# Four-layer graph network: scores of heads 2 and 3 made inside the encoder, and degree additions at other places between the masks

### What is the reference?

```python
h = jnp.maximum(_layernorm(x, axis=-1), 0.0)
x = x + _L0_gnn_ref(h, adj, adj, ...)         # masked exp attention, gates
h = jnp.maximum(_layernorm(x, axis=-1), 0.0)
x = x + _L1_gnn_ref(h, adj, adj, ...)
...
def _L1_gnn_ref(X, local_pattern, ...):       # 4 heads of 64 features
    Xw = jnp.einsum('hnd,hde->hne', Xh, W)
    f1 = jnp.einsum('hnd,hd->hn', Xw, V[:, 0, :, 0])   # "score row" of a head
    f2 = jnp.einsum('hnd,hd->hn', Xw, V[:, 1, :, 0])   # "source scores"
    sig = jax.nn.sigmoid(f1[:, :, None] + f2[:, None, :])
    att = masked_softmax(adj * sig)
    Xa = jnp.einsum('hij,hjd->hid', att, Xw)
...
deg = jnp.maximum((adj != 0).astype(jnp.float32).sum(-1), 1.0)   # used by layer 2
```

### What does the change do?

Layer 0's tail now transposes only the features of heads 0 and 1 of a pass, makes the score row ahead of the source scores, and makes source scores for these heads alone. The features of heads 2 and 3 are transposed in three groups between the encoder's first sets, copied by VectorE, and their source scores are made after set 2. The rows of heads 2 and 3 are made after sets 3 and 4 (before: 1 and 2). VectorE's list of masks, copies, degree additions and scalings is put in another order. The early tanh/exp pieces and the normalization in ScalarE's tail change places too.

```diff
@@ ScalarE
             def copy_pass(p):
                 a, b = PASSES[p]
                 act.wait_ge(t1_mm, p + 1)
-                for f in range(F):
-                    act.activation(ht[:, f * NP + a * P:f * NP + b * P], ps[:, 6 + f, 0:(b - a) * P],
-                                   ACT.Copy).then_inc(t1_copied, 1)
+                act.activation(ht[:, a * P:b * P], ps[:, 6, 0:(b - a) * P], ACT.Copy).then_inc(t1_copied, 1)
...
-            act.wait_ge(f2_copied, 2)
+            act.wait_ge(f2_copied, 1)
             act.wait_ge(frow_ready, 2)
             early(0, 0)
             mix_tanh(2)
             early(2, 0)
             early(4, 0)
-            early(6, 0)
             norm_apply(1, groups=(2,))
             copy_pass(2)
             mix_tanh(3)
+            act.wait_ge(f2_copied, 2)
+            early(6, 0)
             copy_frow0(2)
             act.wait_ge(frow_ready, 3)
             early(0, 1)
+            norm_apply(1, groups=(3,))
             early(2, 1)
-            norm_apply(1, groups=(3,))
             copy_pass(3)
...
+                if hd >= 2:
+                    act.wait_ge(f2b_copied, 1)
@@ VectorE
+            def rest_copy(q):
+                a, b = 4 * q * P, min(4 * q + 4, T) * P
+                dve.wait_ge(rest_mm, q + 1)
+                dve.tensor_copy(ht[:, NP + a:NP + b], ps[:, 6 + q % 2, 0:b - a]).then_inc(rest_copied, 1)
+
+            def rest_f2():
+                dve.wait_ge(f2b_mm, 1)
+                dve.tensor_scalar(f2[:, 2 * T:4 * T].rearrange("p (h t) -> p t h", t=T),
+                                  ps[:, 7, 0:T * H].rearrange("p (t h k) -> p t h k", h=2, k=2)[:, :, :, 1],
+                                  0.5, None, ALU.mult).then_inc(f2b_copied, 1)
...
             dve.wait_ge(frow_ready, NPS)
-            enc_masks(0, 0, 2)
+            enc_masks(0, 0, 1)
+            rest_copy(0)
+            rest_copy(1)
+            enc_masks(0, 1, 2)
+            rest_copy(2)
+            enc_masks(0, 2, 3)
+            rest_f2()
             add_degrees(1)
-            enc_masks(0, 2, 3)
-            copy_frow(2)
+            add_degrees(2)
             enc_masks(0, 3, 4)
-            add_degrees(2)
-            copy_frow(3)
-            enc_masks(0, 4, 5)
             add_degrees(3)
             add_degrees(4)
+            copy_frow(2)
+            enc_masks(0, 4, 5)
+            copy_frow(3)
+            add_degrees(5)
             enc_masks(0, 5, 6)
             mask_range(2 * T, 2 * T + 2)
             copy_pair()
             mask_range(2 * T + 2, set_end(1, 0))
+            add_degrees(6)
             enc_masks(1, 1, 2)
-            add_degrees(5)
+            add_degrees(7)
             invert(0, 0)
             invert(0, 1)
             enc_masks(1, 2, 3)
-            add_degrees(6)
+            add_degrees(8)
+            add_degrees(9)
             invert(0, 2)
             keep(0)
-            enc_masks(1, 3, 4)
-            add_degrees(7)
+            mask_range(set_end(1, 2), set_end(1, 2) + 2)
+            add_degrees(10)
+            mask_range(set_end(1, 2) + 2, set_end(1, 3))
             keep(1)
             keep(2)
             mask_range(set_end(1, 3), set_end(1, 3) + 2)
-            add_degrees(8)
-            mask_range(set_end(1, 3) + 2, set_end(1, 4))
-            add_degrees(9)
-            add_degrees(10)
             scale(0, 0)
+            mask_range(set_end(1, 3) + 2, set_end(1, 3) + 3)
             scale(0, 1)
+            mask_range(set_end(1, 3) + 3, set_end(1, 4))
             enc_masks(1, 5, 6)
             scale(0, 2)
@@ TensorE
-                for f in range(F):
-                    for t in range(a, b):
-                        last = pe.transpose(ps[:, 6 + f, (t - a) * P:(t - a + 1) * P],
-                                            h[:, t * D + f * P:t * D + (f + 1) * P], ident[:, :])
+                for t in range(a, b):
+                    last = pe.transpose(ps[:, 6, (t - a) * P:(t - a + 1) * P], h[:, t * D:t * D + P], ident[:, :])
                 last.then_inc(t1_mm, 1)
 
             def pass_scores(p):
                 a, b = PASSES[p]
                 c, w = pass_cols(p)
-                pe.wait_ge(t1_copied, F * (p + 1))
+                pe.wait_ge(t1_copied, p + 1)
+                pe.matmul(ps[:, 7, 0:w], cb[:, 0:P], ht[:, c:c + w], start=True, stop=True).then_inc(f1_mm, 1)
                 for t in range(a, b):
-                    last = node_product(ps[:, 6, (t - a) * 2 * H:(t - a + 1) * 2 * H], ht, t,
-                                        lambda f: c1[:, f * 32:(f + 1) * 32], 2 * H)
+                    last = pe.matmul(ps[:, 6, (t - a) * H:(t - a + 1) * H], ht[:, t * P:(t + 1) * P], c1[:, 0:H],
+                                     start=True, stop=True)
                 last.then_inc(f2_mm, 1)
-                pe.matmul(ps[:, 7, 0:w], cb[:, 0:P], ht[:, c:c + w], start=True, stop=True).then_inc(f1_mm, 1)
+
+            def transpose_rest(q):
+                if q < 2:
+                    pe.wait_ge(f2_copied, NPS)
+                    pe.wait_ge(frow_ready, NPS)
+                else:
+                    pe.wait_ge(rest_copied, q - 1)
+                for t in range(4 * q, min(4 * q + 4, T)):
+                    last = pe.transpose(ps[:, 6 + q % 2, (t - 4 * q) * P:(t - 4 * q + 1) * P],
+                                        h[:, t * D + P:t * D + 2 * P], ident[:, :])
+                last.then_inc(rest_mm, 1)
+
+            def rest_scores():
+                pe.wait_ge(rest_copied, ER)
+                for t in range(T):
+                    last = pe.matmul(ps[:, 7, t * H:(t + 1) * H], ht[:, NP + t * P:NP + (t + 1) * P], c1[:, 32 + H:32 + 2 * H],
+                                     start=True, stop=True)
+                last.then_inc(f2b_mm, 1)
...
             enc_set(0, 0)
+            transpose_rest(0)
+            transpose_rest(1)
             enc_set(0, 1)
+            transpose_rest(2)
+            enc_set(0, 2)
+            rest_scores()
+            enc_set(0, 3)
             make_frow(2)
-            enc_set(0, 2)
+            enc_set(0, 4)
             make_frow(3)
-            for g in range(3, len(SETS)):
-                enc_set(0, g)
+            enc_set(0, 5)
             enc_set(1, 0)
             gather_sums(0, 0)
             gather_sums(0, 1)
```

More of the change, by code:

```diff
@@ L164, in gnn_stack @@
         deg_added, deg_mm = sem("degrees_added"), sem("degrees_mm")
+        rest_mm, rest_copied, f2b_mm, f2b_copied = (
+            sem("rest_transposed"), sem("rest_copied"), sem("f2_rest_mm"), sem("f2_rest_copied"))
         frow1_mm, frow1_ready, early_tanh = sem("frow1_mm"), sem("frow1_ready"), sem("early_tanh")
@@ L911, in copy_f2 @@
                 dve.wait_ge(f2_mm, p + 1)
-                dve.tensor_scalar(f2[:, :].rearrange("p (h t) -> p t h", t=T)[:, a:b],
-                                  ps[:, 6, 0:(b - a) * 2 * H].rearrange("p (t h k) -> p t h k", h=H, k=2)[:, :, :, 1],
+                dve.tensor_scalar(f2[:, 0:2 * T].rearrange("p (h t) -> p t h", t=T)[:, a:b],
+                                  ps[:, 6, 0:(b - a) * H].rearrange("p (t h k) -> p t h k", h=2, k=2)[:, :, :, 1],
                                   0.5, None, ALU.mult).then_inc(f2_copied, 1)
+            def rest_copy(q):
[7 more added lines that the diff above has]
+                                  0.5, None, ALU.mult).then_inc(f2b_copied, 1)
             dve.wait_ge(cast_act, 1)
@@ L1543, in misc @@
                 else:
-                    pe.wait_ge(f2_copied, NPS)
-                    pe.wait_ge(frow_ready, NPS)
+                    pe.wait_ge(f2b_copied, 1)
                 return 6 + u % 2
```

### Where does the old version spend its time?

How to read it: one execution, slowest core, us unless ns; L and a number is a source line. 1 busy time by engine, 2 the same in 40 slices (tenths; PEclk the granted TensorE clock), 3 DMA queues, 4 the chain that set the end, 5 groups by cost and what they waited for, 6 DMA issues and landing times.

```text
span 522.2 us, 6844 instructions
## 1 busy us (share of the span) xinstructions
PE 472.0 (90%) x2529; PEld 283.1 (54%) x2529; DVE 344.0 (66%) x728; ACT 294.9 (56%) x400; POOL 23.7 (5%) x53
## 2 busy tenths in 40 slices
PE   3999999998696997999889999995899988999995
PEld 2845788885232332333453433374357866767784
DVE  6767379845486878889889674578556765362442
ACT  4772073657899999996589769180612332212221
POOL 3000001000000000000000000001201210000000
PEclk9999999999698998999998999998799999999999
DMA  8950000000143442543614888200000000000001
GB/s 299 412 178 0 1 2 0 2 0 0 52 196 128 204 171 106 215 161 161 209 57 142 300 299 308 71 1 0 1 1 1 0 0 1 2 30 1 30 1 46
DMA packets 15658, 49.49 MB, mean 95 GB/s; under 512 B 2370, under 2 KB 7436, under 8 KB 15628
## 3 DMA queue, kind: packets, MB, share of 16 engines
q1 hardware_dynamic: 15628, 49.09, 25.1%
HBM read 29.64 MB, written 19.44 MB: 94 GB/s over the span
## 4 chain that ended last, share of the span: by engine, by line
PE 68%; DVE 14%; ACT 9%; issue 5%; DMA 1%; POOL 1%; DVEq 0%; ACTq 0%; SPq 0%; POOLq 0%
PE ps L1728 10%; PE ps L1862 9%; PE ps L1437 8%; PE ps L1383 7%; PE ps L1602 7%; PE ps L1848 6%; PE ps L1412 5%; PE ps L1613 4%; PE ps L1772 4%; ACT sb_h L452 2%; ACT sb_shared L601 1%; ACT sb_tt L592 1%; ACT sb_ring L527 1%; DVE sb_ga L1150 1%; DVE sb_bnst L1065 1%
## 5 line engine op out<-in xcount | busy, mean ns | idle before, releaser
L1602 PE MATMUL ps<-sb_ring,sb_h 128*64 128x512 f32 x132 | 59.4, 586 | 6.4 <-DVE sb_rinv L1026 3.5
L1862 PE MATMUL ps<-sb_shared,sb_ring 128*128 128x257 f32 (+1 forms) x242 | 59.7, 383 | 2.3 <-DVE sb_ring L1277 2.3
L1602 PE MATMUL ps<-sb_shared,sb_h 128*64 128x512 f32 x132 | 58.1, 579 | 0.9 <-DVE sb_shared L1005 0.9
L705 ACT ACTIVATE sb_ring<-ps 128x384 f32<-128x384 f32 (+1 forms) x44 | 19.9, 452 | 64.9 <-PE ps L1848 64.9
L592 ACT ACTIVATE sb_tt<-sb_frow,sb_f 128x1356 f32<-128x1356 f32 x40 | 56.4, 1411 | 0.0
L1728 PE MATMUL ps<-sb_shared,sb_h 128*64 128x512 f32 x132 | 52.3, 553 | 1.5 <-DMA sb_shared<-spill 1.4
L1728 PE MATMUL ps<-sb_ring,sb_h 128*64 128x512 f32 x132 | 52.4, 553 | 0.0
L1277 DVE SCALAR_TENSOR_TENSOR sb_ring<-sb_adj_t,sb_epsv,sb_ring 128x384 f32<-128x384 f16 (+1 forms) x44 | 24.7, 569 | 41.7 <-ACT sb_ring L705 41.7
L1862 PEld LDWEIGHTS ps<-sb_shared,sb_ring 128*128 128x128 f32 (+1 forms) x242 | 43.0, 186 | 10.3 <-issue 2.9
L452 ACT ACTIVATE sb_h<-sb_x,sb_nmr,sb_rstd 128x256 f32<-128x256 f32 x44 | 23.5, 588 | 43.2 <-POOL sb_nmr L409 43.2
L1848 PE MATMUL ps<-sb_shared 128*128 128x384 f16 (+1 forms) x264 | 44.1, 307 | 1.2 <-ACT sb_shared L697 1.2
(11 more groups left out here) (202 smaller groups left out, 870.9 us busy)
## 6 DMA issues: line engine op xcount, KB each, us to landing
spill<-sb_ring SPq DMA_DIRECT2D x22, 678.0 KB, 3.1
sb_shared<-spill SPq DMA_DIRECT2D x22, 678.0 KB, 4.8
sb_ring<-in_adj_t SPq DMA_DIRECT2D x4, 678.0 KB, 9.1
spill<-sb_shared SPq DMA_DIRECT2D x4, 678.0 KB, 3.5
sb_ring<-spill SPq DMA_DIRECT2D x4, 678.0 KB, 5.8
sb_tt<-in_adj_t SPq DMA_DIRECT2D x3, 678.0 KB, 13.6
sb_rinv<-in_adj_t SPq DMA_DIRECT2D x2, 678.0 KB, 16.5
sb_gb<-in_adj_t SPq DMA_DIRECT2D x2, 678.0 KB, 18.6
```

Source lines behind the costliest of these rows:

```text
L1602: pe.matmul(ps[b * DH:(b + 1) * DH, c, 0:w], h[:, j * D + hd * DH:j * D + (hd + 1) * DH], enc_slot(n)[:, a:a + w], start=start, stop=stop)
L1862: last = pe.matmul(ps[0:rows_, pass_banks(p) + k, 0:D + 1], ring[:, j * SW + k * P:j * SW + k * P + rows_], h3[:, j * H0:j * H0 + D + 1], ...
```

### How long did it take before?

| | |
|---|---|
| median of 3 runs | 525.41 us (523.61 to 526.76) |
| profiled execution | 524.12 us, span 522.2 us, mean TensorE clock 0.966 |
| busy | PE 472.0 us (90%), DVE 344.0 (66%), ACT 294.9 (56%) |
| 124 to 141 us (end of layer 0's tail) | PE 10.75, DVE 7.03, ACT 11.39 of 17.00 us, granted clock 0.72 |
| 141 to 167 us (first encoder tiles) | PE 20.80, DVE 19.08, ACT 25.84 of 26.00 us, clock 0.89 |
| 167 to 215 us | PE 44.55, DVE 39.66, ACT 48.00 of 48.00 us, clock 0.94 |
| 215 to 240 us | PE 25.00, DVE 20.90, ACT 25.00 of 25.00 us, clock 1.00 |

### Faster or slower?

Slower: a run takes 3.7% more time than it did.

The changed kernel takes 544.95 us (median of 4 runs, 542.58 to 546.43) against 525.14 us before in the same comparison: ratio 1.0371, 95% interval 1.0344 to 1.0399, so 19.8 us slower (by the medians). The profiled execution took 545.83 us with a span of 543.9 us, 21.7 us more than before.

The account below looks back on a forecast made before the run. The prediction took ScalarE, stalled by head 3's late row, to set the pace to the encoder's last exp: 525.4 + 14 (stall) + 1 (clock) - 2 (end of masks), given as 538.5 us, range 531.0 to 545.0.

Parts of the forecast that it names:

- The turns: Encoder, heads 0 and 1: five VectorE reads directly behind masks make VectorE and TensorE alternate; end near 212 us instead of 196.9.
- a round: Encoder, read to read: two masks (3.0 us), two pairs (7.4), copies and additions (1 to 3.5), low-clock restart; 12.5 to 15 us.
- the price of the low clock: Encoder: after a gap TensorE restarts at the low clock, first products taking 3.97 us instead of 2.43.
- which tile a row belonged to: Encoder, ScalarE: the tanh at 193.80 us was taken as tile 23's, expected at about 207 to 209, stalling ScalarE some 14 us.
- 1 (clock): Term of the forecast sum: 1 us added for the clock.
- who sets the pace behind the stall: Encoder after tile 23: ScalarE, stalled some 14 us for head 3's row, sets the pace to the last exp, 242.06 before.
- the tail of layer 0: End of layer 0: fewer copies, earlier score row, half the transposes and earlier normalization start encoder tile 1 3.5 us sooner.
- the end of the masks: Last encoder masks: two additions and a scaling no longer stand ahead of them, giving back 2 us.
- The other side: Encoder: rings of eight tiles hide the turns, ScalarE never waits for row 3; 520 us, with chance 0.05 of faster.

### Why was the prediction right in its direction and too low in its size?

**Main cause.** The change made the kernel 19.8 us slower (525.14 to 544.95 us, ratio 1.0371) because VectorE and TensorE work in turn in the first half of the encoder. Five times VectorE's list has a read of something that TensorE makes after a set, directly behind the masks of that set. VectorE waits for TensorE's backlog (35.2 us in all, 1.7 before), then TensorE waits for a copy and two masks. With the same instructions and two more tiles masked ahead of each read the kernel took 524.87 us, 1.0007 of before. This is shown, not argued.

**The turns, as predicted.** The prediction said that the two engines would work in turn at five reads, with rounds (from one read to the next) of 12.5 to 15 us and an end of heads 0 and 1 near 212 us. The chain shows where the last thing that TensorE made for each read ended: 148.47, 162.41, 177.73, 194.93 and 209.82, and the end of heads 0 and 1 at 219.81. So the rounds were 13.9, 15.3, 17.2 and 14.9 us, and the short last set took 10.0 us. The end came 7.8 us later than forecast. From the last thing that TensorE made for a read to the end of its next pair of tiles passed 9.75, 9.06, 10.76, 8.45 and 9.99 us, where a pair takes 3.70: 29.5 us lost in five turns. The old order lost 6.3 us of this kind at the row of head 2. With the moved work (3.7 us), a slower first pair (1.5 us) and the earlier start (5.4 us) the sum is 29.5 - 6.3 + 3.7 + 1.5 - 5.4 = 23.0 us; measured are 22.9 (196.91 to 219.81).

**Left out of a round: what TensorE makes between the sets.** The prediction added up a round from two masks (3.0 us), two pairs (7.4), copies and additions (1 to 3.5) and a restart at the low clock. But VectorE's next read also waits until TensorE has made what is read, behind the second pair: the last transposes, the source scores, and the rows of heads 2 and 3 took 0.49, 2.56, 2.73 and 2.74 us, 8.5 us in the four full rounds. No term stood for them, and that is about the size of the 7.8 us by which the end was late.

**About right: the price of the low clock.** Of the 29.5 us, 21.2 pass until both tiles of the next pair are masked (4.33, 3.60, 4.90, 3.81 and 4.58); in 14.7 of these TensorE is idle, in the rest it ends transposes or makes the first two products of the first tile alone. The other 8.3 us are slow pairs: from there on a pair took 5.42, 5.46, 5.86, 4.64 and 5.41 us instead of 3.70. That is 0.9 to 2.2 us a turn, where the prediction had read 1.5 from one restart (3.97 us instead of 2.43). Stretches of the kernel after; each line has the stretch, its length, the busy times of PE, PEld (weight loads), DVE, ACT and POOL, and then the granted clock, the DMA share and GB/s:

```profile
152.80:158.22 5.42, 5.42 (x28) 1.63 (x30) 2.91 (x2) 5.42 (x5) 0.00 (x0) 0.69 0.72 294
158.22:162.41 4.19, 4.18 (x31) 1.43 (x31) 0.00 (x0) 4.19 (x5) 0.00 (x0) 1.00 0.11 43
...
166.01:171.47 5.46, 5.46 (x28) 1.61 (x30) 2.90 (x2) 3.83 (x3) 0.00 (x0) 0.69 0.50 200
...
182.63:188.49 5.86, 5.86 (x29) 2.37 (x30) 4.55 (x4) 1.61 (x2) 0.00 (x0) 0.64 0.74 302
```

In the second pair of a round, when TensorE has worked on, the clock is 2.4 GHz (1.00). The pair right behind a turn ran at a mean of 0.69, 0.69, 0.64, 0.81 and 0.70, so for much of it at 1.2 GHz; its products of 512 columns then started every 0.85 us instead of every 0.43. The Trainium skill (Trainium Architecture — The Big Picture, section "What this means for kernel authors") says that TensorE runs at 1.2 or 2.4 GHz depending on recent activity; this trace agrees (0.69 behind a turn, 1.00 one pair later).

**Wrong: which tile a row belonged to.** The prediction read the tanh at 193.80 us as that of tile 23 and moved it to 207 to 209. But the last tanh of the encoder, tile 43, starts at 239.52, and ScalarE makes a tile in 2.54 us without a break, so 193.80 is 18 tiles earlier, tile 25; tile 23 started two tiles sooner. Timeline of ScalarE in the kernel before:

```profile
188.71 1.41 ACT L592 ACTIVATE sb_tt<-sb_frow,sb_f 128x1356 f32<-128x1356 f32 x1
```

The shift that the prediction's own rounds gave was thus, for the middle of that, 208 - 188.7 = 19.3 us and not 14. With it the sum 525.4 + 14 + 1 (clock) - 2, which is 538.4 and not the 538.5 that it was given as, would have been 543.7 us. This is the largest error in the forecast.

**Wrong: who sets the pace behind the stall.** The prediction let ScalarE, stopped by the late row of head 3, decide the second half. Its tile 23 did start late, at 210.49 after 12.2 us of waiting (14 were forecast), and its last exp moved by 21.8 us. But in the changed kernel with head 3 freed from that wait the last exp started 4.1 us sooner and the time stayed at 545.32 us. From 223.19 us to the end of the encoder at 271.4 the chain is all TensorE, which is behind by its own turns.

**Luck in the number.** The last exp, which the prediction followed, moved by 21.8 us, and the last products of the encoder, which decided, by 20.4 (250.9 to 271.4). Only because these two lie so close did the wrong path give nearly the right time. The measured median, 544.95 us, lies 0.05 us inside the upper end of the forecast range (545.0), and two of the four runs lie above it. What was foreseen is the mechanism, the turns; the size was foreseen only loosely.

**Undersized: the tail of layer 0.** The forecast was 3.5 us, measured are 5.05: the tanh of encoder tile 1 starts at 133.92 instead of 138.97. It bought nothing. Even without the turns (two more tiles masked ahead of each read, 524.87 us) ScalarE waited 5.0 us for the row of head 3, which now comes after set 4 and not set 2, and the tile behind that wait started only 0.6 us sooner than before.

**Right: the end of the masks.** Forecast were 2 us back, since additions and a scaling no longer stand ahead of the last masks. That order alone in the kernel before gave 1.8 us (522.82 us, ratio 0.9971). In the changed kernel the stretch from the end of heads 0 and 1 to the end of the encoder shrank by 2.5 us (54.0 to 51.5). From there to the end the changed kernel's profiled run took 1.3 us more; the kernel before, with the new order alone, took 2.1 us more there in its profiled run, so this is within what executions differ by.

**The other side.** The prediction's way to 520 us was that eight slots for tiles hide the turns. They can't: the slots let ScalarE run ahead of VectorE, but VectorE stood still at its read with finished tiles before it (6.7 us at the first one). Nor did 520 us come once the turns were gone: with two more tiles masked ahead of each read the time was 524.87 us, as the late row of head 3 used up the gain of the tail.

### What carries over to other kernels?

When one engine's list has both the masks that feed another engine and a read of that engine's by-product, keep at least one more unit of feed ahead of the read, so that the other engine can go on while the read is served: here two more tiles masked ahead of each of five reads were worth 20 us (544.95 to 524.87). Before moving work into a "free" stretch, follow both in-order lists and ask at every cross read what the other engine still has in hand. The Trainium skill (Trainium Architecture — The Big Picture, section "Inside one NeuronCore") says that each engine has its own instruction stream and that they meet only through semaphores; this trace agrees, and its sign of a bad meeting is a pair of waits that answer each other, VectorE on TensorE (8.8 us, at the source scores) and then TensorE on VectorE (3.4 us). When a round is added up, put in what the other engine must make before it can be read (here 8.5 us in four rounds). Count tiles by the period of the timeline from a known end before a row is taken for a certain tile.

### What did the runs show of the hardware beyond that?

The clock after a gap isn't the same each time. In the first turn of the changed kernel, from 148.47 to 152.80, TensorE was idle for 2.42 us, made two products and was idle for 0.41 us; its next products took 4.14 us (granted clock 0.69 in that pair). In the kernel with head 3 freed from its row the first turn, from 150.35 to 154.67, has the same two idle times, and the next products ran at the full speed (granted clock 1.00):

```profile
149.75 0.60 PE ps L1499 x4
...
154.67 2.49 PE ps L1644 x9
```

So the same turn cost 1.65 us of clock once and nothing the other time (4.14 against 2.49 for the same nine products), and both kernels still ended within their spread of each other. What made the difference stays open.
